# A gate with padded weights, queries of seven heads in one product each, and the steps moved around them

## The chip, the cores and the metric

One core of a Trainium2 chip runs the whole program. The metric is the device time of one execution in microseconds; a kernel's time is the median of its runs.

## The reference

x is (64, 375, 128). Four recurrent steps X = tanh(X W_in + b_in) give outputs tanh((|core| X X) W_out + b_out), which together with tanh(|core0| x x) are averaged and pooled over two neighbouring frames, to h of (64, 187, 128). Then h = h + attn(layernorm(h)), with eight heads:

    scores = einsum('bnd,hde,bme->bhnm', input, Q, input); w = softmax(scores)
    out    = einsum('bhnd,hdk->bhnk', einsum('bhnm,bmd->bhnd', w, input), V)

and h = h + ffn(layernorm(h)). The ffn sends each token to the one of eight experts with the largest logit (logits = xf @ gate_w.T, top_k with K=1, so its weight after softmax is 1), and adds a shared expert with gelu. All is float32.

## The kernel before

Batches are worked in 32 pairs; a pair has 2 x 187 = 374 token columns, features on partitions. The program is a software pipeline of 34 iterations, each of 12 steps (n = 0 to 11), written out by hand for each engine (`step`, run by `iterations`, with a hardware loop of two pairs for most of it). In one iteration `it` the engines work on five pairs: a = it+2 is in the mixer (16 products of 374 columns, `mixer`), b = it+1 gets its pooling, first layernorm and queries, c = it its scores and softmax, d = it-1 the turning back of the attention output, the merge and the second layernorm, and e = it-2 the gate, the choice of expert, the rank of each row and the scatter of rows into lists by expert. Behind the iterations come the shared expert over all tokens (L1201, L1217) and then 101 tiles of 128 rows with their expert (L1313, L1325).

Order on an engine is program order; engines meet by semaphores, each named for what it counts. PE (TensorE) does products and transposes, DVE (VectorE) the maxima of the scores, copies out of PSUM and layernorm, ACT (ScalarE) tanh, exponentials and copies, POOL (GpSimd) squares (L532), sums of the mixer's outputs (L580), roots (L550, L565) and scatters (L536), SP the plain DMAs. PSUM is full: four banks (pT0_ps, pT1_ps, pv_ps, d_ps), two for scores, one for the mixer (mix_ps), one (b_ps) shared in turn by transposes, queries and values of a pair. A mixer product waits until ACT has read the one before it in the bank, a query until DVE has copied the one before.

What the change touches:

- `xnT` holds the normed input of a pair in the order main 128 of batch 0, 59 tails of both, main 128 of batch 1, so that scores can take either batch's 187 keys in one piece. A query (`queries`, L1098 and L1099) is two products, over the 2 x 128 mains and the 2 x 59 tails. Even heads are put out as main, tail and odd heads as tail, main, so that both heads' tails lie side by side for the scores (`scores_of`).
- The gate (L1281): three products with a 128x128 block of `xn2T` as weights and the 128x8 gate moving, at n = 0 of e; DVE copies the logits (L906), chooses at n = 2 (`choose`, L826 to L842), PE ranks at n = 4 (`rank`), DVE places at n = 5 (`place_rows`), POOL scatters one tile at n = 7 and two at n = 10.
- The second layernorm of d: `merge` and statistics at n = 7, POOL's root at n = 8, the scaling at n = 9 (L944), its transposes at n = 10 (L1275), the copy `xn2T` by DVE at n = 11 (L955).
- `xnT` is copied by ACT at n = 6 (L670), behind the tanh of the mixer's product 8.
- The weighted sum (`weighted`, L1168, L1172) runs at n = 3 and n = 9 over four strips of 32 columns of the array: heads 4g to 4g+3, each with weights of 32 columns, to partitions 0, 32, 64 and 96.

## Time and profile before

| what | value |
|---|---|
| median of three runs | 1549.77 us (1549.43 to 1549.98) |
| the profiled execution's own time | 1549.68 us |
| its span, first to last instruction | 1547.9 us |
| mean granted clock of TensorE | 0.998 |
| PE busy | 1519.9 us, 98% |
| DVE / ACT / POOL busy | 1015.9 / 931.2 / 867.4 us |

Busy times are of the whole span; the engines work on different pairs at the same time. A matmul's length in the timeline reaches to its modelled end, so lengths of neighbours overlap; starts don't. An idle time is given in brackets with what ended it.

### The profile page before, as it was taken

The page shows a single profiled execution, that of the slowest core. Times are in us where ns is not written, and L with a number is a line of the kernel's source. Part 1 is how long each engine was busy: PE and PEld are TensorE (multiplying, and loading weights), DVE is VectorE, ACT ScalarE, POOL GpSimd, SP SyncE. Part 2 cuts the span into 40 slices and gives each one's busy share as a digit, 9 for nine tenths or more (in the row PEclk, how much of TensorE's full clock was granted, in tenths as well). Part 3 has the DMA queues.
Part 4 walks back from the last instruction along what each step waited for, and adds up shares of the span by engine and source line. Part 5 has one row for each costly group of instructions (what it writes and reads, how often), then busy time and mean ns, then how long its engine had stood idle before and what let it go on. Part 6 is the DMA issues. An engine that isn't in the chain of part 4 may idle for free.

```text
span 1547.9 us, 39518 instructions
## 1 busy us (share of the span) xinstructions
PE 1519.9 (98%) x11309; PEld 1280.6 (83%) x11310; DVE 1015.9 (66%) x2935; ACT 931.2 (60%) x2131; POOL 867.4 (56%) x1079
## 2 busy tenths in 40 slices
PE   6999999999999999999999999999999999999997
PEld 2788888888888888888888888888787799999997
DVE  4567777677777777777677777678411147777775
ACT  4666666666666666666666666665433345555553
POOL 4555666665666665666665666662220026666665
PEclk9999999999999999999999999999999999999999
DMA  3001000011000011000011000001374423333332
GB/s 128 11 21 36 26 27 27 27 36 35 25 25 27 27 36 35 25 25 27 25 38 35 25 25 27 26 30 52 116 218 126 111 57 46 48 48 47 48 47 28
DMA packets 88128, 71.57 MB, mean 46 GB/s; under 512 B 10112, under 2 KB 79744, under 8 KB 87936
## 3 DMA queue, kind: packets, MB, share of 16 engines
q1 hardware_dynamic: 69616, 57.48, 12.9%
q0 software_dynamic: 17872, 13.01, 5.8%
q8 instruction: 35, 0.57, 0.2%
q10 hardware_dynamic: 576, 0.27, 0.1%
q14 instruction: 29, 0.24, 0.1%
HBM read 39.28 MB, written 32.10 MB: 46 GB/s over the span
## 4 chain that ended last, share of the span: by engine, by line
PE 96%; DVE 2%; ACT 1%; issue 0%; DMA 0%; POOL 0%; POOLq 0%; SPq 0%; ACTq 0%; DVEq 0%
PE side_ps L1066 16%; PE score_ps L1130 15%; PE side_ps L1098 7%; PE bank L1313 6%; PE score_ps L1313 6%; PE bank L1217 5%; PE bank L1150 5%; PE bank L1066 5%; PE side_ps L1099 3%; PE bank L1168 3%; PE bank L1325 3%; PE side_ps L1325 3%; PE score_ps L1201 3%; PE side_ps L1201 3%; PE bank L1172 3%; PE bank L1151 2%
## 5 line engine op out<-in xcount | busy, mean ns | idle before, releaser
L532 POOL TENSOR_TENSOR sq<-xl 128x374 f32<-128x374 f32 x240 | 194.4, 810 | 209.6 <-ACT xl L643 209.1
L1130 PE MATMUL score_ps<-xnT,wide 128*128 128x187 f32 x1512 | 305.2, 324 | 0.0
L902 DVE TENSOR_REDUCE neg_max<-score_ps 128x2 f32<-128x374 f32 x378 | 204.9, 542 | 133.0 <-PE score_ps L1130 123.9
L1130 PEld LDWEIGHTS score_ps<-xnT,wide 128*128 128x128 f32 x1512 | 244.3, 188 | 38.8 <-issue 0.6
L815 DVE COPY wide<-side_ps 128x374 f32<-128x374 f32 x253 | 138.2, 546 | 120.0 <-PE side_ps L1099 114.0
L643 ACT ACTIVATE xl<-side_ps,b_in_sb 128x374 f32<-128x374 f32 x248 | 142.0, 573 | 105.6 <-PE side_ps L1066 102.6
L580 POOL TENSOR_TENSOR z_sum<-z_sum,z 128x374 f32<-128x374 f32 x192 | 186.3, 994 | 12.9 <-ACT z L643 12.8
L678 ACT ACTIVATE wide<-score_ps,neg_max 128x187 f32<-128x187 f32 x378 | 136.5, 414 | 44.2 <-DVE neg_max L902 44.0
L615 POOL DMA_INDIRECT out_rows<-h_raw,tile_ids x76 | 118.9, 1564 | 78.4 <-DVE h_raw L1034 65.1
L1066 PE MATMUL side_ps<-xl,w_in_sb 128*128 128x374 f32 x372 | 155.0, 498 | 0.1
L1098 PE MATMUL side_ps<-xnT,q_sb 128*128 128x256 f32 x506 | 151.2, 380 | 0.6 <-ACT xnT L670 0.6
L678 ACT ACTIVATE prob<-score_ps,neg_max 128x187 f32<-128x187 f32 (+1 forms) x378 | 136.2, 414 | 22.4 <-DVE neg_max L902 22.3
L609 POOL CAST tile_ids<-z 128x1 int32<-128x1 f32 x101 | 77.1, 763 | 125.9 <-DMA z<-sorted_rows 101.2
L536 POOL DMA_INDIRECT sorted_rows<-rows,place_i x96 | 102.3, 1066 | 79.2 <-DVE place_i L861 44.7
L653 ACT ACTIVATE pT<-bank 128x374 f32<-128x374 f32 x128 | 62.2, 486 | 101.8 <-PE bank L1151 101.7
L1098 PEld LDWEIGHTS side_ps<-xnT,q_sb 128*128 128x128 f32 x506 | 89.0, 190 | 31.7 <-ACT xnT L670 0.8
L1066 PE MATMUL side_ps<-sq,w_out_c 128*128 128x374 f32 x256 | 105.7, 495 | 4.1 <-DVE sq L801 2.7
L1313 PE MATMUL bank<-xn,up_w 128*128 128x128 f32 x808 | 106.8, 275 | 0.0
L1099 PEld LDWEIGHTS side_ps<-xnT,q_sb 128*128 128x128 f32 x506 | 95.6, 189 | 13.5
L1313 PE MATMUL score_ps<-xn,up_w 128*128 128x128 f32 x808 | 106.7, 275 | 0.0
L643 ACT ACTIVATE z<-bank,b_out_sb 128x374 f32<-128x374 f32 x128 | 73.2, 572 | 55.4 <-PE bank L1066 55.2
L1066 PE MATMUL bank<-sq,w_out_c 128*128 128x374 f32 x256 | 102.2, 481 | 0.6 <-DVE sq L801 0.6
(179 smaller groups left out, 3392.6 us busy)
## 6 DMA issues: line engine op xcount, KB each, us to landing
xin<-in_xT SPq DMA_DIRECT2D x31, 374.0 KB, 3.1
z<-sorted_rows SPq DMA_DIRECT2D x101, 66.0 KB, 1.8
xn2T_store<-xn2T SPq DMA_DIRECT2D x32, 187.0 KB, 2.9
sq<-xn2T_store SPq DMA_DIRECT2D x31, 192.0 KB, 2.5
h_store<-rows SPq DMA_DIRECT2D x32, 128.0 KB
wide<-in_w SPq DMA_DIRECT2D x16, 256.0 KB, 3.8
w_sb<-in_w SPq DMA_DIRECT2D x1, 2048.0 KB, 9.4
h_store<-rows SPq DMA_DIRECT2D x32, 59.0 KB
```

The lines of the kernel that those rows point to most:

```text
L532: gp.tensor_tensor(sq[i][:, h, :], xl[i][:, h, :], xl[i][:, h, :], ALU.mult).then_inc(s["squared"], 1)
L580: gp.tensor_tensor(z_sum[:, h, :], left[:, h, :], right[:, h, :], ALU.add)\
L615: gp.indirect_dma_start(out, bass.IndirectOffsetOnAxis(ap=tile_ids[n % RES][:, :], axis=0), res[n % RES][:, :], None, bounds_check=ROWS - ...
L643: act.activation(dst[:, h, :], mix_bank(a, u)[:, 0:FRAMES], ACT.Tanh, bias=bias[:, i:i + 1])\
L678: e = act.activation(prob[hp % 2][0:score_rows(n), row, half * HALF:half * HALF + TOK], scores_in(c, n)[:, t, :], ACT.Exp, bias=neg_max[0: ...
L815: dve.tensor_copy(qx[p][:, j // 2, :, HALF * (j % 2):HALF * (j % 2) + HALF], src).then_inc(s["qx_ok"], 1)
L902: dve.tensor_reduce(neg_max[0:score_rows(n), n % 4, :], scores_in(c, n), AX.X, ALU.max, negate=True)\
L1066: pe.matmul(mix_bank(a, u)[:, 0:FRAMES], w[:, i, :], rhs[:, h, :], start=True, stop=True)\
L1098: pe.matmul(out[:, :, main:main + 128], q_sb[:, j, :], mains_of(xnT[p][:, :]), start=True, stop=True)
L1099: pe.matmul(out[:, :, tail:tail + M1], q_sb[:, j, :], tails_of(xnT[p]).rearrange("p (b n) -> p b n", b=2), start=True, stop=True)\
L1130: v = pe.matmul(out[:, t, :], q, xnT[p][:, half * HALF:half * HALF + TOK], start=True, stop=True)
L1313: m = pe.matmul(up_ps[2 * i + n % 2][:, c * 128:c * 128 + 128], up_w[n % SLOTS][:, i, c * 128:c * 128 + 128], xgT[n % 2][:, :], start=True ...
```

## The change

The gate has its weights and its moving part exchanged: the gate's 128x8 is padded with zeros to 128x32 (`gate_pad`) and stands as weights three times, in three strips of the array, with 128 columns of `xn2T` moving. The logits come out turned, 96x128, in the free columns of pv_ps; DVE copies them (`lgT`), PE turns them back with one transpose into d_ps, and DVE chooses straight from PSUM. The steps from the second layernorm on are set later: merge and statistics n = 8, root n = 10, scaling n = 11, transposes n = 0 of the next iteration, copy by ACT n = 1, gate n = 3 ahead of the weighted sum, copy n = 4, turning back and choice n = 5, rank n = 6, placing and first scatter n = 7, second scatter n = 10, third scatter n = 2 of the next iteration. SP stores a pair's rows behind that copy.

The queries of heads 1 to 7 are one product over 374 columns. For it the input is kept in two orders: DVE makes three copies within SBUF (`turned_copies`, at n = 6 ahead of everything else), so that both "main, tail" and "tail, main" of both batches can be read at an even distance. Head 0 stays as it was, and comes ahead of the mixer's product 9. ACT copies the normed input ahead of its tanh of product 8. Each query of heads 1 to 7 waits for the copies too, and up to five waits stand ahead of the gate.

```diff
xn = sb("xn", [128, RT, D])
-xnT = [sb(f"xnT{i}", [128, 2 * MAIN2]) for i in range(2)]
+xnT_all = [sb(f"xnT{i}", [128, 2 * COLS]) for i in range(2)]
+xnT = [x[:, TOK:TOK + 2 * MAIN2] for x in xnT_all]
 QX = HEADS * COLS
...
 xn2T = sb("xn2T", [128, PADDED])
-logits = sb("logits", [128, RT, E])
+gate_pad = sb("gate_pad", [128, 32])
+lgT = sb("lgT", [32 * RT, 128])
 top = sb("top", [128, RT, 8])
...
     def step(it, par):
-        a, b, d, e = it + 2, it + 1, it - 1, it - 2
+        a, b, d, e, f = it + 2, it + 1, it - 1, it - 2, it - 3
         for n in range(STEPS):
...
                       .then_inc(s["x_squared"], 1)
-            if n == 8 and runs(d):
+            if n == 10 and runs(d):
                 wait_apart(gp, s["mean2"], d * RT + RT, s["filled"])
...
                       .then_inc(s["z_added"], 1)
+            if n == 2 and runs(f):
+                scatter_rows(2, 1 - par)
             if n == 7 and runs(e):
...
             if n == 10 and runs(e):
-                for t in range(1, RT):
-                    scatter_rows(t, par)
+                scatter_rows(1, par)
...
+    scatter_rows(2, (PAIRS - 1) % 2)
     gp.wait_ge(s["pad_ok"], 1)
...
+    def xnT_copy(b, par):
+        wait(act, s["xn_tr"], b + 1)
+        act.activation(xnT[1 - par][:, 0:COLS], b_ps[:, 0:COLS], ACT.Copy).then_inc(s["xnT_ok"], 1)
     def step(it, par):
-        a, b, c, d = it + 2, it + 1, it, it - 1
+        a, b, c, d, e = it + 2, it + 1, it, it - 1, it - 2
         for n in range(STEPS):
...
                                ACT.Copy).then_inc(s["pTB_ok"], 1)
+            if n == 6 and runs(b) and not alone(b):
+                xnT_copy(b, par)
             if runs(a) and m != 1:
...
                                scale=1.0 / (2 * (LAYERS + 1))).then_inc(s["h_out"], 1)
-            if n == 6 and runs(b):
-                wait(act, s["xn_tr"], b + 1)
-                act.activation(xnT[1 - par][:, 0:COLS], b_ps[:, 0:COLS], ACT.Copy).then_inc(s["xnT_ok"], 1)
+            if n == 6 and alone(b):
+                xnT_copy(b, par)
             if runs(c):
...
                 mixer_tanh(a, 4 * hp + 1 + m)
+            if n == 1 and runs(e) and not last_pair(e):
+                wait(act, s["xn2_tr"], e + 1)
+                wait(act, s["xn2T_stored"], e * 16)
+                act.activation(xn2T[:, :], d_ps[:, 0:PADDED], ACT.Copy).then_inc(s["xn2T_ok"], 1)
             if runs(a) and n in (7, 8):
...
+    def turned_copies(b, p):
+        wait(dve, s["xnT_ok"], b + 1)
+        x = xnT[p]
+        dve.tensor_copy(xnT_all[p][:, 0:M1], x[:, 128:TOK])
+        dve.tensor_copy(xnT_all[p][:, M1:TOK], x[:, 0:128])
+        dve.tensor_copy(x[:, COLS:COLS + M1], x[:, TOK:MAIN2]).then_inc(s["xnT_twice"], 1)
     def qx_copy(b, j, p):
...
-        wait_apart(dve, s["logits_ok"], e + 1, s["gp_const"])
+        wait_apart(dve, s["lg_tr"], e + 1, s["gp_const"])
-            dve.max(top[:, t, :], logits[:, t, :]).then_inc(s["top_ok"], 1)
+            dve.max(top[:, t, :], d_ps[:, 32 * t:32 * t + E]).then_inc(s["top_ok"], 1)
         wait_apart(dve, s["top_ok"], e * RT + RT, s["gp_const"])
         for t in range(RT):
...
                 add_shared(ADDED.index((it, n)))
+            if n == 6 and runs(b) and not alone(b):
+                turned_copies(b, 1 - par)
             if m == 0 and runs(q):
...
                    .then_inc(s["max_ok"], 1)
-            if n == 1 and runs(e):
-                wait(dve, s["gate_mm"], e + 1)
-                dve.tensor_copy(logits[:, :, :], d_ps[:, 0:RT * E].rearrange("p (t e) -> p t e", t=RT))\
-                   .then_inc(s["logits_ok"], 1)
             if n == 0 and runs(c):
                 qx_copy(c, 7, par)
+            if n == 1 and last_pair(e):
+                dve.wait_ge(s["xn2_tr"], PAIRS)
+                dve.wait_ge(s["xn2T_stored"], (PAIRS - 1) * 16)
+                dve.tensor_copy(xn2T[:, :], d_ps[:, 0:PADDED]).then_inc(s["xn2T_ok"], 1)
             if n == 1 and runs(b):
...
                 values_copy(c, par)
-            if n == 2 and runs(e):
-                choose(e)
             if n == 3 and runs(b):
...
                 weighted_copy(1)
+            if n == 4 and runs(e):
+                wait(dve, s["gate_mm"], e + 1)
+                dve.tensor_copy(lgT[:, :], pv_ps[0:32 * RT, COLS:COLS + 128]).then_inc(s["lgT_ok"], 1)
             if n == 4 and runs(b):
...
             if n == 5 and runs(e):
+                choose(e)
+            if n == 7 and runs(e):
                 place_rows(e, par)
+            if n == 6 and alone(b):
+                turned_copies(b, 1 - par)
             if n >= 6 and runs(b):
                 qx_copy(b, n - 6 + (n > 9), 1 - par)
-            if n == 7 and runs(d):
+            if n == 8 and runs(d):
                 merge(d, 1, 1 - par)
-            if n == 7 and runs(d):
+            if n == 8 and runs(d):
                 wait(dve, s["h2_ok"], d * 2 + 2)
                 layernorm([h2[1 - par][:, t, :] for t in range(RT)], st2, mv2, "stat2", "mean2", d)
-            if n == 9 and runs(d):
+            if n == 11 and runs(d):
                 wait(dve, s["rstd2_ok"], d + 1)
...
                                       rstd2[:, t:t + 1], ALU.subtract, ALU.mult).then_inc(s["xn2_ok"], 1)
-            if n == 11 and runs(d):
-                wait(dve, s["xn2_tr"], d + 1)
-                wait(dve, s["xn2T_stored"], d * 16)
-                dve.tensor_copy(xn2T[:, :], d_ps[:, 0:PADDED]).then_inc(s["xn2T_ok"], 1)
+            if isinstance(it, int) and (it, n) == (0, 11):
+                dve.wait_ge(s["attn_weights"], 48)
+                dve.tensor_copy(gate_pad[:, 0:E], gate_sb[:, :]).then_inc(s["gate_ready"], 1)
...
             wait(pe, s["oT_ok"], {3: a * 2 - 5, 7: a * 2 - 4, 11: a * 2 - 4, 15: a * 2 - 3}[u])
+            if u == 7:
+                wait(pe, s["lgT_ok"], a - 3)
         if outer:
...
                 pe.wait_ge(s["mix_act"], PAIRS * 16)
-        out = query_bank(b, j)[:, 0:COLS].rearrange("p (b n) -> p b n", b=2)
-        tail, main = (128, 0) if j % 2 == 0 else (0, M1)
-        pe.matmul(out[:, :, main:main + 128], q_sb[:, j, :], mains_of(xnT[p][:, :]), start=True, stop=True)
-        pe.matmul(out[:, :, tail:tail + M1], q_sb[:, j, :],
-                  tails_of(xnT[p]).rearrange("p (b n) -> p b n", b=2), start=True, stop=True)\
-          .then_inc(s["qx_mm"], 1)
+        if j == 0:
+            out = query_bank(b, j)[:, 0:COLS].rearrange("p (b n) -> p b n", b=2)
+            pe.matmul(out[:, :, 0:128], q_sb[:, j, :], mains_of(xnT[p][:, :]), start=True, stop=True)
+            pe.matmul(out[:, :, 128:TOK], q_sb[:, j, :],
+                      tails_of(xnT[p]).rearrange("p (b n) -> p b n", b=2), start=True, stop=True)\
+              .then_inc(s["qx_mm"], 1)
+            return
+        wait(pe, s["xnT_twice"], b + 1)
+        tokens = (xnT[p].rearrange("p (b n) -> p b n", b=2) if j % 2 == 0 else
+                  xnT_all[p][:, :].rearrange("p (b n) -> p b n", b=2))[:, :, 0:TOK]
+        pe.matmul(query_bank(b, j)[:, 0:COLS].rearrange("p (b n) -> p b n", b=2), q_sb[:, j, :], tokens,
+                  start=True, stop=True).then_inc(s["qx_mm"], 1)
...
           .then_inc(s["pT_tr"], 1)
+    def gate(e, a):
+        wait(pe, s["gate_ready"], 1)
+        wait(pe, s["xn2T_ok"], e + 1)
+        wait(pe, s["oT_ok"], e * 2 + 3 if not isinstance(e, int) or e + 1 < PAIRS else PAIRS * 2)
+        wait(pe, s["lgT_ok"], e)
+        if runs(a):
+            wait(pe, s["mix_act"], a * 16 + 4)
+        else:
+            pe.wait_ge(s["mix_act"], PAIRS * 16)
+        for t in range(RT):
+            g = pe.matmul(pv_ps[32 * t:32 * t + 32, COLS:COLS + 128], gate_pad[:, :],
+                          xn2T[:, t * 128:t * 128 + 128], start=True, stop=True)
+        g.then_inc(s["gate_mm"], 1)
+    def logits_T(e):
+        wait(pe, s["lgT_ok"], e + 1)
+        wait(pe, s["attn_ok"], e * 2 + 3 if not isinstance(e, int) or e + 1 < PAIRS else e * 2 + 2)
+        pe.transpose(d_ps[:, 0:32 * RT], lgT[:, :], ident[0:32 * RT, 0:32 * RT]).then_inc(s["lg_tr"], 1)
...
         wait(pe, s["chosen_ok"], e + 1)
-        wait(pe, s["attn_ok"], e * 2 + 3 if not isinstance(e, int) or e + 1 < PAIRS else e * 2 + 2)
         pe.matmul(d_ps[:, 0:RT * E + E].rearrange("p (t e) -> p t e", e=E), before[:, :], chosen[:, :, :],
...
                 queries(c, 7, par)
+            if n == 0 and runs(e):
+                wait(pe, s["xn2_ok"], e * RT + RT)
+                three_transposes(lambda t: d_ps[:, t * 128:t * 128 + 128],
+                                 lambda t: rows[par][:, t, 0:D], s["xn2_tr"])
             if n == 1 and runs(c):
...
                 if runs(e):
-                    wait(pe, s["logits_ok"], e + 1)
+                    wait(pe, s["xn2T_ok"], e + 1)
                 heads_T(d, 0)
...
                 pooled_T(b)
-            if n == 4 and runs(e):
-                rank(e)
+            if n == 3 and runs(e):
+                gate(e, a)
             if n == 3 and runs(d):
                 weighted(d, 1, 1 - par, a)
-            if n == 6 and runs(d):
-                wait(pe, s["next_ok"], d)
-                heads_T(d, 1)
+            if n == 5 and runs(e):
+                logits_T(e)
             if n == 7 and alone(b):
...
                 weighted(c, 0, par, a)
+            if n == 6 and runs(b) and not alone(b):
+                queries(b, 0, 1 - par)
             if m < 2 and runs(a):
                 mixer(a, 4 * hp + 1 + m)
+            if n == 6 and runs(e):
+                rank(e)
+            if n == 7 and runs(d):
+                wait(pe, s["next_ok"], d)
+                heads_T(d, 1)
             if runs(b) and n == (6 if alone(b) else 5):
                 normed_T(b)
-            if n == 6 and runs(b) and not alone(b):
-                queries(b, 0, 1 - par)
             if n == 9 and runs(b):
...
                 tails_T(q, two)
-            if n == 10 and runs(d):
-                wait(pe, s["xn2_ok"], d * RT + RT)
-                three_transposes(lambda t: d_ps[:, t * 128:t * 128 + 128],
-                                 lambda t: rows[1 - par][:, t, 0:D], s["xn2_tr"])
-            if n == 0 and runs(e):
-                wait(pe, s["xn2T_ok"], e + 1)
-                for t in range(RT):
-                    g = pe.matmul(d_ps[:, t * E:t * E + E], xn2T[:, t * 128:t * 128 + 128],
-                                  gate_sb[:, :], start=True, stop=True)
-                g.then_inc(s["gate_mm"], 1)
...
```

## Rows read from the trace of the kernel before

**Rows 1.** The page, part 1: engine, busy us, share of the span, instructions.

```profile
PE 1519.9 (98%) x11309; PEld 1280.6 (83%) x11310; DVE 1015.9 (66%) x2935; ACT 931.2 (60%) x2131; POOL 867.4 (56%) x1079
```

**Rows 2.** Windows of one steady pair: busy us of each engine, granted clock, DMA share.

```profile
674.79:707.99 33.20, 33.20 (x245) 27.10 (x244) 24.01 (x77) 22.33 (x54) 21.51 (x28) 1.00 0.10 29
```

**Rows 3.** Timeline, the gate: start us, length us, engine, line, operation, output from input.

```profile
677.35 0.73 PE L1281 MATMUL bank<-gate_sb,xn2T 128*128 128x8 f32 x6
...
677.93 0.87 PE L1130 MATMUL score_ps<-xnT,wide 128*118 128x187 f32 x4
...
678.65 0.38 PE L1150 MATMUL bank<-ident,prob 128*128 128x128 f32 x2
```

**Rows 4.** Timeline of PE, a weighted sum.

```profile
650.28 0.80 PE L1130 MATMUL score_ps<-xnT,wide 128*128 128x187 f32 x4
651.00 0.53 PE L1168 MATMUL bank<-pT,xv 128*32 128x187 f32 x8
651.35 0.50 PE L1172 MATMUL bank<-pT,xv_tail 118*32 118x187 f32 x8
651.67 0.50 PE L1168 MATMUL bank<-pT,xv 128*32 128x187 f32 x8
```

**Rows 5.** Timeline of PE, one query.

```profile
658.45 0.49 PE L1071 MATMUL bank<-ident,oT 128*128 128x128 f32 x3
658.77 0.79 PE L1066 MATMUL side_ps<-xl,w_in_sb 128*128 128x374 f32 x2
659.40 0.59 PE L1098 MATMUL side_ps<-xnT,q_sb 128*128 128x256 f32 x2
659.84 0.38 PE L1099 MATMUL side_ps<-xnT,q_sb 128*128 128x118 f32 x2
660.05 0.80 PE L1130 MATMUL score_ps<-xnT,wide 128*118 128x187 f32 x4
```

**Rows 6.** Timeline of DVE, the choice of experts, first row and the one behind.

```profile
682.09 0.29 DVE L828 MAX8 top<-logits 128x8 f32<-128x8 f32 x3
...
683.57 0.55 DVE L897 COPY pT<-bank 128x374 f32<-128x374 f32 x1
```

**Rows 7.** Timeline of ACT and POOL around the normed input.

```profile
690.40 0.72 ACT L678 ACTIVATE prob<-score_ps,neg_max 128x187 f32<-128x187 f32 x2
...
691.21 0.57 ACT L643 ACTIVATE xl<-side_ps,b_in_sb 128x374 f32<-128x374 f32 x1
...
691.86 0.81 POOL L532 TENSOR_TENSOR sq<-xl 128x374 f32<-128x374 f32 x1 [0.31 <-ACT xl L643]
```

**Rows 8.** Timeline of DVE, second merge and layernorm, first row and the one behind.

```profile
695.52 0.22 DVE L784 RECIPROCAL rden<-bank 128x12 f32<-128x12 f32 x1
...
697.58 0.51 DVE L902 TENSOR_REDUCE neg_max<-score_ps 128x2 f32<-128x374 f32 x1
```

**Rows 9.** Groups by form: line, engine, operation, shapes, count, busy us, mean ns, idle.

```profile
L821 DVE COPY oT<-bank 128x118 f32<-128x118 f32 x64 | 17.3, 271 | 0.0
```

**Rows 10.** Timeline, scalings beside a square; then line 944: ns min/median/max.

```profile
700.64 1.41 DVE L944 TENSOR_SCALAR rows<-rows,mv,rstd 128x128 f32<-128x128 f32 x3
...
700.91 0.80 POOL L532 TENSOR_TENSOR sq<-xl 128x374 f32<-128x374 f32 x1
...
L944 DVE TENSOR_SCALAR rows<-rows,mv,rstd x96: 330/382/1017, 103.0 to 1103.8; 128x128 f32<-128x128 f32 x96
```

**Rows 11.** Timeline of PE, last rank product.

```profile
1113.82 1.46 PE L1201 MATMUL score_ps<-sq,sw_sb 128*128 128x384 f32 x4
...
1116.40 0.18 PE L1185 MATMUL bank<-chosen,before 128*128 128x32 bf16 x1
```

**Rows 12.** Timeline of DVE and POOL where a pair ends.

```profile
707.87 0.55 DVE L815 COPY wide<-side_ps 128x374 f32<-128x374 f32 x1 [0.72 <-PE side_ps L1099]
...
708.29 1.01 POOL L580 TENSOR_TENSOR z_sum<-z_sum,z 128x374 f32<-128x374 f32 x1
...
708.34 0.55 DVE L955 COPY xn2T<-bank 128x384 f32<-128x384 f32 x1
```

More of the change, by code:

```diff
@@ L824, in choose @@
             def choose(e):
[L826 removed]
+                wait_apart(dve, s["lg_tr"], e + 1, s["gp_const"])
                 for t in range(RT):
[L828 removed]
+                    dve.max(top[:, t, :], d_ps[:, 32 * t:32 * t + E]).then_inc(s["top_ok"], 1)
                 wait_apart(dve, s["top_ok"], e * RT + RT, s["gp_const"])
                 for t in range(RT):
[L831 removed]
+                    dve.max_index(top_i[:, t, :], top[:, t, :], d_ps[:, 32 * t:32 * t + E]).then_inc(s["topi_ok"], 1)
                 wait(dve, s["topi_ok"], e * RT + RT)
@@ L952, in step @@
                     if n == 11 and runs(d):
-                        wait(dve, s["xn2_tr"], d + 1)
-                        wait(dve, s["xn2T_stored"], d * 16)
-                        dve.tensor_copy(xn2T[:, :], d_ps[:, 0:PADDED]).then_inc(s["xn2T_ok"], 1)
+                        wait(dve, s["rstd2_ok"], d + 1)
+                        wait(dve, scattered[1 - par], (d - 1 + par) * (RT * 8))
+                        for t in range(RT):
+                            dve.tensor_scalar(rows[1 - par][:, t, 0:D], h2[1 - par][:, t, :], mv2[:, t, 0:1],
+                                              rstd2[:, t:t + 1], ALU.subtract, ALU.mult).then_inc(s["xn2_ok"], 1)
+                    if isinstance(it, int) and (it, n) == (0, 11):
+                        dve.wait_ge(s["attn_weights"], 48)
+                        dve.tensor_copy(gate_pad[:, 0:E], gate_sb[:, :]).then_inc(s["gate_ready"], 1)
             iterations(dve, step)
@@ L1152, in probs_T @@
                   .then_inc(s["pT_tr"], 1)
+            def gate(e, a):
[7 more added lines that the diff above has]
+                    pe.wait_ge(s["mix_act"], PAIRS * 16)
+                for t in range(RT):
+                    g = pe.matmul(pv_ps[32 * t:32 * t + 32, COLS:COLS + 128], gate_pad[:, :],
[5 more added lines that the diff above has]
+                pe.transpose(d_ps[:, 0:32 * RT], lgT[:, :], ident[0:32 * RT, 0:32 * RT]).then_inc(s["lg_tr"], 1)
             def weighted(q, g, p, a):
@@ L1273, in step @@
                         tails_T(q, two)
-                    if n == 10 and runs(d):
-                        wait(pe, s["xn2_ok"], d * RT + RT)
-                        three_transposes(lambda t: d_ps[:, t * 128:t * 128 + 128],
-                                         lambda t: rows[1 - par][:, t, 0:D], s["xn2_tr"])
-                    if n == 0 and runs(e):
-                        wait(pe, s["xn2T_ok"], e + 1)
-                        for t in range(RT):
-                            g = pe.matmul(d_ps[:, t * E:t * E + E], xn2T[:, t * 128:t * 128 + 128],
-                                          gate_sb[:, :], start=True, stop=True)
-                        g.then_inc(s["gate_mm"], 1)
             iterations(pe, step)
```

14 lines of the change are left out of this document (5 added, 9 removed).

## The prediction

> **What bounds the kernel now.** I read the page's first part, then one steady stretch by windows, then the timeline of the tensor engine (PE), then those of the others. PE is busy for 98% of the span [rows 1], and in the 33.20 us between the first xin products of two pairs it is busy for all 33.20, at a granted clock of 1.00, which is the 2.4 GHz level; the vector engine (DVE) is busy 24.01, ScalarE (ACT) 22.33, GpSimd (POOL) 21.51 [rows 2]. All pairs but the first and last few repeat this 33.20. So what PE saves per pair comes off, unless another engine's work, late by its own queue, makes PE wait. Duration is the wrong column for a PE price: a matmul shows its pipelined end. I take the distance from one group's start to the next group's start.
>
> **The gate.** Today three products with the 128x128 normed rows as weights and 8 columns moving: from 677.35 to 677.93 is 0.58, and the scores behind them then last 0.72 to the next start [rows 3] where four passes of 187 columns otherwise take 0.64 (0.32 for two, [rows 4]). So the gate costs 0.58 + 0.08 = 0.66 per pair. The new gate has weights of 32 columns, 128 columns moving, and its three outputs on partitions 0, 32 and 64. The nearest row is the weighted sum: eight passes of 187 columns over four such strips go from 651.35 to 651.67, 0.32, that is two passes' time and not eight [rows 4]. For 128 columns: 0.32 x 128/187 = 0.22. It stands just ahead of the weighted sum, which already pays for the change into strips (the scores ahead of it last 0.72, [rows 4]), so no new change is paid. Bounds: 0.22 side by side, 6 x 0.11 = 0.66 one after another. I take 0.22. The turning back of the logits is one transpose: three take 0.32 (658.45 to 658.77, [rows 5]), so 0.11. The rank product and the transposes of the normed rows only move. Gate: -0.66 + 0.22 + 0.11 = -0.33 per pair.
>
> **The queries.** Head by head 256 columns and 118 columns take 0.44 + 0.21 = 0.65 (659.40 to 660.05); a product over 374 columns takes 0.63 (658.77 to 659.40) [rows 5]. The columns are the same in number; what goes is two passes' fixed part. Rounded starts give 0.02; as some mixer products take 0.64, between 0.005 and 0.02. I take 0.012 x 7 heads = 0.08 per pair. The Trainium skill (TensorE: Matmul & The Clock Gate, section "Wait — 56ns, not 53.3ns?") has a fixed 2.5 ns per matmul in the 2.4 GHz state; by it two passes fewer would be 5 ns a head and 1.1 us in the kernel, where the rows give some 2.7.
>
> **PE's sum**: -0.33 - 0.08 = -0.41 per pair, 33.20 to 32.79, times 32 is -13.1 us.
>
> **What must arrive in time.** I set the start of a pair's xin product to 0 (674.79 in the shown pair) and walk the new order with these distances. A DVE or ACT instruction starts 0.20 after the PE group it reads.
> The transposes of the normed rows now stand at 1.90, ahead of the second xin product. ACT's copy of them (0.48) fits between its tanh of the third product and its copy of the tails, done at 6.4; PE asks for it at 6.7. The gate's copy on DVE delays the normalisation behind it by 0.2; the latter ends at 14.3 and PE's transposes come at 14.7. The choosing of experts now starts at 14.95, after the logits' transpose, and takes 683.57 - 682.09 = 1.48 [rows 6] (plus up to 0.3 if reading PSUM is slower), to 16.4; the rank product waits for it at 17.9: hidden. ACT now makes the normed input ahead of the ninth tanh: its exponentials of step 5 start at 15.61 today (690.40, 0.72 long [rows 7]) and 0.3 earlier in the new order, as PE is; so the input copy runs 15.9 to 16.4, and PE's first query comes at 16.6: margin 0.2. The second merge and second layernorm (697.58 - 695.52 = 2.06 [rows 8]) move to step 8, behind a query copy, and hold DVE 23.6 to 25.7; the maximum of step 9 slips by 1.4, its query copy ends 27.2, PE asks at 27.35: margin 0.15. POOL's place_i wait comes later, its scatter of one tile goes into the next pair's step 2, where it sat idle; SP's stores of a pair come some 5 us later and its next xin load behind them still has 27 us. The extra waits on the queries name a semaphore that is met long before.
>
> **The three copies** (59, 128, 59 columns) are DVE's, in SBUF. Nearest rows: 118 columns out of PSUM take 271 ns [rows 9], 128 columns in SBUF 330 at the least [rows 10], each overlapping its neighbour; together between 0.35 and 0.8, I take 0.45: 16.45 to 16.9. They push the maximum of step 6 from 17.06 to 17.35 and the copy of query 0 to 18.4, which PE needs at 19.1; the tanh behind the exponential ends 19.2, PE's tenth mixer product is at 19.7. Hidden, if nothing holds the copies up.
>
> **Where I add.** At the first and last pair the queries aren't hidden and the copies lie on the way: 2 x 0.4 = 0.8. In the very last iteration the rank product (1116.40 today, behind 2.58 us of shared products from 1113.82, [rows 11]) now comes straight behind the logits' transpose: PE waits 0.2 + 1.5 = 1.7. Margins of 0.15 won't all hold; as an allowance, a fifth of one in each steady pair: 0.03 x 30 = 0.9. Sum: -13.1 + 0.8 + 1.7 + 0.9 = -9.7. The profiled execution took 1549.68 (span 1547.9 and 1.8 around it), 0.09 under the median 1549.77. Forecast 1549.7 - 9.7 = 1540.0; its own range 1536 to 1544.
>
> **Rivals.**
> *The normed rows fall behind POOL's sums (slower).* Today three scalings of 128 columns take 1.41 where POOL's square runs beside them, and single ones of this line go from 330 to 1017 ns [rows 10]: such a one has waited for a whole POOL instruction. The Trainium skill (SBUF — State Buffer, section "Who interferes with whom") says the pair of ports between the two is an exclusive lock and the later one blocks fully; by that rule, too, the order of issue decides. The scalings move to step 11, behind the last query copy. That copy starts at 707.87 and DVE's next at 708.34, while POOL's sums of 1.0 each start at 708.29 [rows 12]. In the new order: query copy 32.64, scalings at 33.10, 33.36, 33.62; POOL has one scatter fewer but the two root instructions more there (1.2 for 1.3), so its sums start at about 33.45. Then the third scaling alone waits, until 34.5, which is 1.7 in the next pair, and PE asks at 1.9: my case. If the sums come 0.1 earlier, two scalings wait, until 2.65: PE loses 0.8 in each pair, -9.7 + 0.8 x 30 = +14.3: 1564. The point from which it decides is the second scaling's start against the first sum's. If it falls so in every other pair, 1552.
> *The copies fall behind POOL's square (same).* The square of the ninth product starts at 17.07 today (691.86), 0.08 after its tanh (691.21 + 0.57); that tanh was ahead of the input copy and is now behind it [rows 7]. New: tanh ends 16.87, square 16.95, the last copy is issued 16.7. If choosing takes 0.3 longer it waits until 17.8; step 6's maximum then slips to 18.2, tanh to 20.0, and PE waits 0.35 per pair: -9.7 + 0.35 x 30 = +0.8: 1550.5.
> *Small waits everywhere*: half of the 0.41 goes back, -6.6 + 2.5: 1545.6. For it: margins of 0.15 at three places; against it: PE shows no wait in a steady pair now.
> *The change doesn't do what it says*: the three gate products run one after another. +0.44 x 32 = +14.1: 1554. Against it speaks the weighted sum, which has the same shape of weights.
>
> **Chances.** Forecast 0.58; small waits 0.12; copies behind the square 0.12; rows behind the sums 0.13 (0.08 in all pairs, 0.05 in half); no side by side 0.05. Faster by over 0.2% (3.1 us, about what a measurement tells from no change): 0.58 + 0.12 = 0.70. Within 0.2%: 0.12 + 0.05 = 0.17. Slower: 0.08 + 0.05 = 0.13. Range 1536 to 1552: out are 0.13 above and some 0.04 below.
>
> **What would show it.** In the timeline of PE: six gate passes from start to next start 0.22 ahead of the weighted sum; a query in 0.63; 32.8 between two pairs' first xin products. PE's idle time ahead of the transposes of rows, released by the scalings (line of the step 11 normalisation), would show the first rival; DVE's turned copies at over 0.5 us each the second; score or mixer products that wait for ACT, the third. I am wrong if the pair is longer than 33.0.

## The result and the profile after

The changed kernel takes 1615.4 us (median of 4 runs, 1614.3 to 1616.1) where the kernel before took 1549.6 (4 runs beside them): ratio 1.042, 95% interval 1.041 to 1.044. The forecast was 1540.0 with a range of 1536 to 1552. The change makes the kernel 4.2% slower, and the prediction had the wrong sign.

The page of the changed kernel, part 1 (answers [rows 1]), its chain of waits by engine, and the window of one steady pair (answers [rows 2]; columns as there):

```profile
PE 1531.4 (95%) x10893; PEld 1203.5 (75%) x10894; DVE 1103.3 (68%) x3002; ACT 927.4 (58%) x2162; POOL 876.2 (54%) x1079
...
PE 82%; DVE 13%; issue 4%; ACT 1%; DVEq 0%; DMA 0%; POOL 0%; POOLq 0%; SPq 0%; ACTq 0%
```

```profile
674.85:710.20 35.35, 33.66 (x232) 24.66 (x231) 27.30 (x79) 22.15 (x55) 21.88 (x28) 1.00 0.09 27
```

A pair now takes 35.24 and 35.36 in turn, 35.29 on average, where it took 33.20. The clock is 1.00 as before. PE has 1.7 us without work in each pair, and DVE is busy 27.30 instead of 24.01: it holds instructions that last longer, not many more of them. In the profiled execution (span 1612.5 against 1547.9) 56.2 us are lost up to the last pair's xin product and 8.5 behind it.

Where PE waits. Timeline of the changed kernel, PE, where a steady pair begins:

```profile
674.85 0.80 PE L1097 MATMUL side_ps<-xin,w_in_sb 128*128 128x374 f32 x2
675.48 0.80 PE L1167 MATMUL score_ps<-xnT,wide 128*128 128x187 f32 x4
676.12 0.79 PE L1137 MATMUL side_ps<-xnT,q_sb 128*128 128x374 f32 x2
678.54 0.55 PE L1102 MATMUL bank<-ident,rows 128*128 128x128 f32 x3 [1.63 <-DVE rows L980]
678.92 0.79 PE L1097 MATMUL side_ps<-xin,w_in_sb 128*128 128x374 f32 x2
```

From the query's start to the next start it is 2.42 where 0.63 is the work: PE waits 1.8 for DVE's scalings of the normed rows, and it does so in every pair. The same place one pair on, all engines' timeline, rows of DVE and POOL and the transposes that wait (the xin product starts at 710.20):

```profile
709.67 1.09 POOL L538 DMA_INDIRECT sorted_rows<-rows,place_i  x1 [0.20 <-issue]
710.08 0.55 DVE L838 COPY wide<-side_ps 128x374 f32<-128x374 f32 x1 [0.71 <-PE side_ps L1137]
...
710.54 3.27 DVE L980 TENSOR_SCALAR rows<-rows,mv,rstd 128x128 f32<-128x128 f32 x3
710.79 1.91 POOL L582 TENSOR_TENSOR z_sum<-z_sum,z 128x374 f32<-128x374 f32 x2
...
712.66 0.80 POOL L534 TENSOR_TENSOR sq<-xl 128x374 f32<-128x374 f32 x1
...
713.87 0.55 PE L1102 MATMUL bank<-ident,rows 128*128 128x128 f32 x3 [1.60 <-DVE rows L980]
```

Read it by the lengths. The three scalings last 3.27 together, against 1.41 in [rows 10]. One by one they are 2.26, 0.84 and 0.33: the first is issued 0.25 before the first sum starts and ends only when both sums are over, the second stands beside the square, the third goes free. The instructions of line 980 (min, median, max in ns), and who waited for them (us, times):

```profile
L980 DVE TENSOR_SCALAR rows<-rows,mv,rstd x96: 332/836/2415, 110.8 to 1169.5; 128x128 f32<-128x128 f32 x96
...
  PEld bank L1102: 64.0, 30
  PE bank L1102: 46.2, 29
```

The wait stands in two rows, since PE's weight load waits first; the two overlap.

The second place is step 6, the choosing of experts and the three turned copies behind it:

```profile
692.19 0.98 POOL L582 TENSOR_TENSOR z_sum<-z 128x374 f32<-128x374 f32 x1 [0.22 <-ACT z L647]
692.68 0.52 DVE L856 CAST top_f<-top_i 128x3 f32<-128x3 uint32 x1
...
693.55 0.18 DVE L831 COPY xnT<-xnT 128x59 f32<-128x59 f32 x1
693.64 0.89 POOL L534 TENSOR_TENSOR sq<-xl 128x374 f32<-128x374 f32 x1 [0.47 <-ACT xl L647]
693.65 0.22 DVE L832 COPY xnT<-xnT 128x128 f32<-128x128 f32 x1
693.78 0.80 DVE L833 COPY xnT<-xnT 128x59 f32<-128x59 f32 x1
694.50 0.53 DVE L922 COPY pT<-bank 128x374 f32<-128x374 f32 x1
```

The third copy is as small as the first and lasts 0.80 instead of 0.18, until POOL's square is over (694.53). Ahead of it the cast of line 856, a part of the choosing, lasts 0.52 and ends just behind POOL's sum (693.17). In the kernel before POOL was idle there, and the same cast was short:

```profile
683.03 0.17 DVE L833 CAST top_f<-top_i 128x3 f32<-128x3 uint32 x1
```

So choosing takes 1.86 (691.69 to 693.55) where it took 1.48, and the copies are issued later by that much. The third place is step 8, where the second merge now stands. DVE's timeline there, and POOL's:

```profile
700.78 0.22 DVE L799 RECIPROCAL rden<-bank 128x12 f32<-128x12 f32 x1
701.03 0.36 DVE L801 TENSOR_TENSOR attn<-bank,rden 128x192 f32<-128x192 f32 x1
701.42 0.75 DVE L808 TENSOR_TENSOR rows<-h_res,attn 128x192 f32<-128x192 f32 x1
...
703.23 0.51 DVE L922 COPY pT<-bank 128x374 f32<-128x374 f32 x1
```

```profile
700.02 1.93 POOL L582 TENSOR_TENSOR z_sum<-z_sum,z 128x374 f32<-128x374 f32 x2
701.92 0.92 POOL L534 TENSOR_TENSOR sq<-xl 128x374 f32<-128x374 f32 x1
```

The addition of line 808 lasts 0.75 here, where its counterpart in the kernel before had a mean of 0.36; merge and layernorm take 2.45 (700.78 to 703.23) instead of 2.06 [rows 8]. DVE's query copy comes later by that, and PE's next query waits for it: from the mixer product ahead of that query to the score product behind it are 1.60 (703.84 to 705.44, the last rows of PE below), where the kernel of the run "The square waits", with this layernorm in its old step, has 1.37.

The gate does what the change says. PE's timeline: the gate ahead of the first weighted sum, then a weighted sum without a gate:

```profile
685.75 0.31 PE L1202 MATMUL bank<-xn2T,gate_pad 128*32 128x128 f32 x3
685.79 0.35 PE L1226 MATMUL bank<-pT,xv 128*32 128x187 f32 x1
685.89 0.29 PE L1202 MATMUL bank<-xn2T,gate_pad 128*32 128x128 f32 x3
...
687.38 0.90 PE L1097 MATMUL side_ps<-xl,w_in_sb 128*128 128x374 f32 x2
```

```profile
702.43 0.53 PE L1226 MATMUL bank<-pT,xv 128*32 128x187 f32 x8
...
703.84 0.90 PE L1097 MATMUL side_ps<-xl,w_in_sb 128*128 128x374 f32 x2
704.70 0.90 PE L1137 MATMUL side_ps<-xnT,q_sb 128*128 128x374 f32 x2
705.44 0.80 PE L1167 MATMUL score_ps<-xnT,wide 128*118 128x187 f32 x4
```

With the gate it is 1.63 from start to the next product, without it 1.41: the six passes cost 0.22, and they even run among those of the weighted sum.

### The profile page after: what moved, and what is told of

It is laid out like the page before. It is cut to its first block, busy times and chain, and to the rows that moved or that the text cites. A ratio compares the mean times of both kernels' runs of the same rounds, so it can differ in the third digit from the quotient of the medians.

```text
span 1612.5 us, 39110 instructions
## 1 busy us (share of the span) xinstructions
PE 1531.4 (95%) x10893; PEld 1203.5 (75%) x10894; DVE 1103.3 (68%) x3002; ACT 927.4 (58%) x2162; POOL 876.2 (54%) x1079
## 4 chain that ended last, share of the span: by engine, by line
PE 82%; DVE 13%; issue 4%; ACT 1%; DVEq 0%; DMA 0%; POOL 0%; POOLq 0%; SPq 0%; ACTq 0%
PE side_ps L1097 12%; PE score_ps L1167 11%; PE side_ps L1137 8%; PE bank L1368 6%; PE score_ps L1368 6%; PE bank L1274 5%; PE bank L1097 5%; DVE rows L980 4%; PE bank L1187 4%; PE bank L1380 3%; PE bank L1230 3%; PE side_ps L1380 3%; PE bank L1226 3%; PE score_ps L1258 3%; PE side_ps L1258 3%
## 5 line engine op out<-in xcount | busy, mean ns | idle before, releaser
L534 POOL TENSOR_TENSOR sq<-xl 128x374 f32<-128x374 f32 x240 | 198.0, 825 | 291.4 <-ACT xl L647 290.6
L1167 PEld LDWEIGHTS score_ps<-xnT,wide 128*128 128x128 f32 x1512 | 249.1, 187 | 54.6 <-ACT prob L688 0.6
L1137 PE MATMUL side_ps<-xnT,q_sb 128*128 128x374 f32 x442 | 180.7, 490 | 2.5 <-DVE wide L838 0.8
L1137 PEld LDWEIGHTS side_ps<-xnT,q_sb 128*128 128x128 f32 x442 | 74.4, 189 | 39.7 <-DVE wide L838 23.1
L1368 PEld LDWEIGHTS bank<-xn,up_w 128*128 128x128 f32 x808 | 98.3, 192 | 0.2 <-issue 0.2
L1368 PEld LDWEIGHTS score_ps<-xn,up_w 128*128 128x128 f32 x808 | 98.3, 192 | 0.0
L980 DVE TENSOR_SCALAR rows<-rows,mv,rstd 128x128 f32<-128x128 f32 x96 | 96.4, 1057 | 1.3 <-POOL rstd L567 1.3
```

The lines of the kernel that those rows point to most:

```text
L534: gp.tensor_tensor(sq[i][:, h, :], xl[i][:, h, :], xl[i][:, h, :], ALU.mult).then_inc(s["squared"], 1)
L980: dve.tensor_scalar(rows[1 - par][:, t, 0:D], h2[1 - par][:, t, :], mv2[:, t, 0:1], rstd2[:, t:t + 1], ALU.subtract, ALU.mult).then_inc(s[ ...
L1137: pe.matmul(query_bank(b, j)[:, 0:COLS].rearrange("p (b n) -> p b n", b=2), q_sb[:, j, :], tokens, start=True, stop=True).then_inc(s["qx_m ...
L1167: v = pe.matmul(out[:, t, :], q, xnT[p][:, half * HALF:half * HALF + TOK], start=True, stop=True)
L1368: m = pe.matmul(up_ps[2 * i + n % 2][:, c * 128:c * 128 + 128], up_w[n % SLOTS][:, i, c * 128:c * 128 + 128], xgT[n % 2][:, :], start=True ...
```

## The experiments

Two theories first. A: PE's sum came out as forecast, and what is lost is DVE instructions that wait while POOL runs a sum or a square. B and its later relatives: the place in the order, the extra work on DVE, or the queue of GpSimd costs by itself. The letters are those of the recorded expectations. Ratios are to the kernel before; "pair" is the mean distance between the first xin products of two steady pairs.

**Scalings early.** Merge to step 7, GpSimd's root to step 8, the scalings to step 9; all else as changed.

```diff
-                    if n == 8 and runs(d):
+                    if n == 7 and runs(d):
                         merge(d, 1, 1 - par)
...
-                    if n == 11 and runs(d):
+                    if n == 9 and runs(d):
                         wait(dve, s["rstd2_ok"], d + 1)
```

> The changed kernel (1615.4 us) with the second layernorm back at its old steps: merge and statistics at n = 7, POOL's root at n = 8, scaling at n = 9; everything else as changed. Its trace has a pair every 35.30 us, of which PE waits 1.85 ahead of the transposes of the normed rows for DVE's three scalings, 0.53 at step 7 and 0.24 at step 9. Theory A (the scalings are held by POOL's scatter and the two sums queued behind it): the 1.85 go, the rest stays: 1615.4 - 1.85 x 30 = 1560, between 1555 and 1566. Theory B (the transposes cost PE a wait wherever the scaling stands, because the new place at n = 0 is too early for the chain): over 1590.

1557.1 us, ratio 1.004 (1.003 to 1.005), pair 33.27. Merge, root and scalings back in their old steps are worth 58 of the 66 us lost. The copies are as changed, and the third still lasts 0.80.

**Scalings early, queries in two products, no copies.** As above, and the queries and the query input as in the kernel before.

```diff
+                pe.matmul(out[:, :, main:main + 128], q_sb[:, j, :], mains_of(xnT[p][:, :]), start=True, stop=True)
...
-                    if n == 6 and runs(b) and not alone(b):
-                        turned_copies(b, 1 - par)
```

> As e1_scale_early, and the queries of all heads as two products again, without the three copies: the padded gate and its moved steps alone. Theory A: both places where DVE's two-port instructions meet POOL are gone, what is left is the gate's -0.33 per pair and the 1.7 us at the end: 1549.6 - 10.6 + 1.7 = 1541, between 1538 and 1546. Theory B (the padded gate or the places of its steps themselves cost PE something): not under 1549.

1544.9, ratio 0.997 (0.995 to 0.998), pair 32.89: the gate with its moved steps gives 0.31 a pair, where 0.33 was forecast.

**No copies, scalings where the change put them.** The second edit alone.

> The changed kernel with the queries as two products again and without the three copies; scaling at n = 11 as changed. Theory A: the 0.53 per pair of step 7 go, 0.08 come back, the wait of 1.85 stays: 1615.4 - 0.45 x 31 = 1601, between 1597 and 1606. If copies and scalings feed each other (DVE's lateness at step 6 carried to step 11), it falls further, under 1590.

1599.0, ratio 1.031 (1.030 to 1.033), pair 34.81. The copies cost 16 us net of what the queries give; the scalings are still 3.38 together.

**Scalings early, copies by ScalarE** behind its tanh of step 6.

```diff
+                    if n == 6 and runs(b):
+                        turned_copies(b, par)
...
+                act.activation(whole[:, 0:M1], x[:, 128:TOK], ACT.Copy)
```

> As e1_scale_early, with the three copies made by ACT behind its tanh of product 8 in place of DVE: same bytes, but no DVE instruction that could be held by POOL. Theory A (it is the hold, not the copies' work): the whole sum of the prediction comes, 1549.6 - 13.1 + 1.7 + 0.8 and a few small waits: 1540, between 1537 and 1546. Theory C (the copies' work in front of step 6's maximum is what costs, on any engine): 1550 to 1560.

1540.9, ratio 0.994 (0.992 to 0.995), pair 32.75: what PE's sum said (32.79).

**The sums wait.** The changed kernel, nothing moved; POOL waits ahead of its step 11 sums until the scalings are done. DVE has the same instructions in the same places.

```diff
+                    if n == 11 and runs(d):
+                        wait_apart(gp, s["xn2_ok"], d * RT + RT, s["filled"])
                     if runs(a) and n in (5, 8, 9, 11):
```

> The changed kernel (1615.4 us, scaling at n = 11) with one wait more: POOL starts its two sums of n = 11 only when DVE's three scalings are done. No instruction is taken away and POOL does them 1 us later. Theory A (the scalings are held by POOL instructions in flight): without the sums the first scaling waits at most for the rest of the scatter, so it takes 0.35 to 0.6 in place of 2.26, all three some 1.1, and PE finds them done: 1615.4 - 1.85 x 30 = 1560, between 1555 and 1573. Theory B (they are late because they stand behind the last query copy): no gain, 1610 or more.

1563.0, ratio 1.008 (1.006 to 1.010), pair 33.47. Timeline of this kernel, DVE's scalings and POOL around them:

```profile
681.88 0.85 DVE L982 TENSOR_SCALAR rows<-rows,mv,rstd 128x128 f32<-128x128 f32 x3
```

```profile
681.00 1.09 POOL L538 DMA_INDIRECT sorted_rows<-rows,place_i  x1 [0.20 <-issue]
683.04 1.91 POOL L584 TENSOR_TENSOR z_sum<-z_sum,z 128x374 f32<-128x374 f32 x2 [0.95 <-ACT xl L649]
```

This row decides: the same scalings, issued in the same scatter, take 0.85 when no sum stands ready behind it. A scatter by itself doesn't hold them up, and neither does the place.

**Scatter away.** The scatter of the second tile goes from step 10 to the next pair's step 2.

```diff
                     if n == 2 and runs(f):
+                        scatter_rows(1, 1 - par)
                         scatter_rows(2, 1 - par)
```

> The changed kernel with the scatter of n = 10 set behind, to n = 2 of the next pair, beside the third. Behind POOL's root there are then the two sums at once, 1.1 earlier, and no scatter in front of them. Theory A: DVE's first scaling, issued in the middle of the sums, waits for both to end (1.0 in place of 2.26), the others for nothing or for one square: PE waits 0 to 0.9 in place of 1.85, so 1560 to 1585. If the scatter played no part, in holding or in time, over 1600.

1580.4, ratio 1.019 (1.018 to 1.021), pair 34.06. With the scatter gone the sums, too, start earlier against the scalings. These are 0.91, 0.34 and 0.95: the first waits for the sum then running, the second gets in, the third meets the square. None waits for two sums.

**The square waits.** Scalings early, and POOL waits for the turned copies ahead of the square of step 6.

```diff
+                    if n == 6 and runs(b) and runs(a) and not alone(b):
+                        wait_apart(gp, s["xnT_twice"], b + 1, s["filled"])
                     if runs(a) and m == 0 and not squared_by_dve(a):
```

> e1_scale_early (1557.1 us, copies by DVE) with one wait more: POOL starts its square of the ninth product at n = 6 only when DVE's three copies are done. Theory A (the third copy is held by that square, 800 ns for 59 columns, and step 6's maximum with it): the 0.53 per pair go, 1557.1 - 0.53 x 30 = 1541, between 1539 and 1546. Theory C (the copies' own work in front of the maximum): 1552 or more.

1541.6, ratio 0.994 (0.992 to 0.996), pair 32.75. The instructions of the third copy in this kernel (min, median, max ns):

```profile
L835 DVE COPY xnT<-xnT x32: 183/184/188, 38.0 to 1043.1; 128x59 f32<-128x59 f32 x32
```

**Both wait.** The changed kernel with both of POOL's waits, nothing moved or undone.

> The changed kernel with both waits on GpSimd: its sums of step 11 wait until the three scalings are done, and its square of the ninth mixer product waits until the three turned copies are done. Nothing of the change is undone or moved. Theory A (two collisions on the ports between DVE and GpSimd are all that the change ran into, and they add): the sums' wait alone gave a steady pair of 33.47 and 1563.0 us; the copies' 0.5 us goes too, so the pair is 32.9 to 33.0 and the time 1545 to 1549, the third copy takes under 200 ns and the three scalings 340 ns each. What is left over 32.79 is the late merge and layernorm (0.24 a pair in the changed kernel). Theory B (a later place costs by itself, whoever holds the ports: one collision hides behind the other): pair 33.2 or more and time over 1554.

1551.3, ratio 1.000 (0.9995 to 1.001), pair 33.02, copies and scalings at full speed:

```profile
L984 DVE TENSOR_SCALAR rows<-rows,mv,rstd x96: 335/340/345, 113.2 to 1107.5; 128x128 f32<-128x128 f32 x96
```

```profile
L837 DVE COPY xnT<-xnT x32: 181/183/186, 38.6 to 1052.3; 128x59 f32<-128x59 f32 x32
```

Two waits on GpSimd, without any other edit, take 64 us off. The pair is just above what theory A had (32.9 to 33.0), and the time is 2 us above its bound. I had left out the two ends: behind the last pair's xin product it is 545.2 against 541.1, and from the first pair's xin product to the fourth's it is 2.6 longer.

**Scalings ahead of the query copy.** In the changed kernel they go ahead of the query copy in step 11, 0.94 us earlier against the sums (1.19 ahead of them instead of 0.25).

```diff
+                    if n == 11 and runs(d):
+                        wait(dve, s["rstd2_ok"], d + 1)
...
                     if n >= 6 and runs(b):
                         qx_copy(b, n - 6 + (n > 9), 1 - par)
```

> The changed kernel (1615.4 us) with DVE's three scalings still in step 11 but ahead of the last query copy instead of behind it, so 0.5 us earlier, beside POOL's scatter and well before the two sums; POOL's order is as changed. Theory A (a scaling issued while only the scatter runs goes at once, 340 ns as in e5_sums_wait; it is the sums behind it that hold it): three scalings in 0.85, PE's wait of 1.85 goes, 1560, between 1556 and 1575. Theory D (the scatter holds the scalings too, until its end, and the sums are next): scalings of over 1 us, 1600 or more.

1624.2, ratio 1.047 (1.046 to 1.049), pair 35.49: slower, and a miss of theory A. The time is theory D's, its reason isn't: the scatter doesn't hold the first two scalings. Timeline of this kernel, DVE, then POOL:

```profile
681.18 3.22 DVE L967 TENSOR_SCALAR rows<-rows,mv,rstd 128x128 f32<-128x128 f32 x3 [0.26 <-POOL rstd L567]
```

```profile
681.25 1.09 POOL L538 DMA_INDIRECT sorted_rows<-rows,place_i  x1 [0.20 <-issue]
682.37 1.91 POOL L582 TENSOR_TENSOR z_sum<-z_sum,z 128x374 f32<-128x374 f32 x2
```

The first two take 0.35 and 0.34. The third is issued 0.67 before the sums start and still ends behind both (2.7). The query copy now stands behind it, so PE waits ahead of its next query product, not ahead of the transposes: 2.60 from the score product's start to the query's (682.39 to 684.99), where that takes 0.64.

**A gap ahead of the sums.** A small fill by GpSimd (128x64, 0.17) between scatter and sums.

```diff
+                    if n == 11:
+                        gp.memset(spare[:, :], 0.0)
```

> The changed kernel with a small fill of a spare 128x64 tile on POOL ahead of the two sums of n = 11, so that they start some 0.1 to 0.3 us later than the scatter's end and 0.4 to 0.6 behind the first scaling's issue. Theory E (the first scaling loses to a sum only when that is queued within some 0.36 us of its issue): the first takes 340 ns, the second meets a sum: PE waits 0.8 to 1.0 in place of 1.85: 1583 to 1595. Theory F (any POOL instruction standing ready behind the scatter wins over the waiting scaling): the fill and the sums all go first, 1615 or a little more.

1620.8, ratio 1.045 (1.043 to 1.047), pair 35.40; the first scaling is still 2.36. So the wait isn't bound to the sum being the very next instruction behind the scatter. The gap came out smaller than planned: the sums start 0.34 behind the first scaling's issue, inside the 0.36 of theory E, so this run doesn't test that theory. The run before does: its third scaling lost to sums that start 0.67 later.

**Scalings first, no scatter.** The last two moves together: ahead of the query copy, and the scatter away.

> The changed kernel with the three scalings ahead of the last query copy in step 11 (which alone gave 35.49 a pair, 1624 us, third scaling 2.7 us) and with GpSimd's scatter of the second tile moved from step 10 to the next pair's step 2, so that no scatter stands in front of the sums when the scalings are issued. Theory F (a scaling issued while a scatter runs and a sum stands ready behind it waits for scatter and sums; without the scatter the issue order decides as the skill has it): the scalings are issued before the sums or during one of them, none takes over 1.1 us, the score product's wait of 1.96 in each pair goes, pair 33.4 to 33.9, time 1559 to 1575. Theory G (the two sums, one behind the other, keep the ports together, scatter or not): one scaling takes 1.8 to 2.3 us, pair 34.3 or more, time over 1585.

1590.0, ratio 1.026 (1.024 to 1.027), pair 34.36. DVE's timeline of this kernel, then POOL's:

```profile
694.75 2.21 DVE L967 TENSOR_SCALAR rows<-rows,mv,rstd 128x128 f32<-128x128 f32 x3
```

```profile
694.71 1.91 POOL L582 TENSOR_TENSOR z_sum<-z_sum,z 128x374 f32<-128x374 f32 x2
```

The scalings are 1.01, 1.02 and 0.34: the first is issued 0.05 after the first sum and waits for that one, the second for the second sum. So none crosses two sums (theory F's mark), but the time is theory G's. (The wait that the expectation puts to the score product is that of the query product behind it.) The reason: I had not seen that the sums, too, come earlier when the scatter is gone. It is the wait by single instructions that the prediction's first rival described.

**The ends kept.** Scalings early, copies by ScalarE, but no copies and the old queries at the first and last pair, and one of the shared products moved from ahead of the logits' turning back to behind it, so that it fills PE's wait for the last rank product.

```diff
-                    if n == 6 and runs(b):
+                    if n == 6 and runs(b) and not alone(b):
                         turned_copies(b, par)
```

> e4_early_act_copies (1540.9 us) with the two ends mended: the first and the last pair take their queries as two products without copies, and the last iteration does a shared product between the logits' turning back and the rank product (which PE waits 1.61 for in e4's trace). The steady pair stays at 32.75. 1540.9 - 1.6 - 0.7 to 2.0: 1538, between 1536.5 and 1539.5. If what the ends cost lies elsewhere, 1540 to 1541.

1539.5, ratio 0.993 (0.991 to 0.995), pair 32.75: 0.7% faster than the kernel before, 4.7% faster than the changed one.

## Why the prediction was wrong, step by step

*PE's sum* was right to 0.04. The gate's passes cost 0.22 as forecast; the logits' transpose takes 0.085 to the next start (0.11 forecast); a query over 374 columns takes 0.629 against 0.644, 15 ns less and not 12. Where no collision makes PE wait, the pair is 32.75 (three runs); forecast 32.79. Two small misses stand in it: the gate gave 0.31 and not 0.33, the joined queries with what goes with them 0.14 (32.89 to 32.75) and not 0.08.

*The step that failed is "What must arrive in time"*, with the rule under its first rival. It walked DVE's queue with lengths that an instruction has alone, and let POOL delay only one that is issued after POOL's has started. The starts came out within 0.1 of what was worked out: scalings 0.34 behind the xin product (0.31 forecast), sums at 0.59 (0.66). But the first scaling doesn't go free beside the scatter; it waits for scatter and both sums, 2.26. I expected only the third to wait, until 1.7; all are done at 3.61 and PE asks at 1.9. The rival "The normed rows fall behind POOL's sums" had the right place at a chance of 0.13, and its condition was all but met: the sums start 0.25 behind the first scaling, where 0.35 was forecast and the second scaling would have followed at 0.26. But by it the first scaling goes free and PE loses 0.8; the first waited too, and the runs show 1.82. Nor is the start of the sums the point that decides: in the run with the scalings first, one that was issued 0.67 ahead of them still lost.

The Trainium skill (SBUF — State Buffer, section "Who interferes with whom") has the ports of the two engines under an exclusive lock that blocks the later one fully. That an instruction waits fully, the lengths of 0.80 and 2.26 agree with; that the order of issue decides, the recorded starts don't: the scaling issued 0.25, and in another run 0.67, ahead of the sum lost. The measurement decides, so a recorded start of POOL can't be taken as the moment from which it holds the ports.

*The copies* were treated as a rival that excludes the first. Both happened. The copy's wait is that rival's mechanism, and its condition (choosing takes 0.3 longer) was met, with 0.38. But that wasn't the reading of PSUM: 0.35 of it is the cast that stood beside a sum, one more collision that the walk had left out. Making the square wait is worth 33.47 - 33.02 = 0.45 a pair; 0.35 was forecast.

*The margin of 0.15 at step 9* was a third collision of the same kind: the addition in the merge came beside a sum. Merge and layernorm took 0.39 more, and PE lost 0.23 there. No run takes this collision away alone: that the margin would have held without it is worked out (0.39 - 0.15 = 0.24), not shown.

The runs split the pair's loss: 35.29 as changed, 33.47 when the sums wait (1.82 for the scalings), 33.02 when the square waits too (0.45 for the copies), 32.75 where merge and scalings are also back in their old steps (0.27, by PE's rows the loss at step 9). The cast's collision stays in all of them, since choosing moved to step 5, and PE doesn't wait for it there. Of the 64.6 us between the two profiled spans, 56.2 arise up to the last pair's xin product, nearly all in the steady pairs, with 2.09 more each. The 8.5 behind it are split by the same runs: it is 549.6 as changed, 545.6 when the sums wait, 545.2 when the square waits too, 544.5 where no collision makes PE wait, and 541.1 in the kernel before.

*The ends* were under-sized. Without the waits for DVE it is 544.5 behind the last xin product against 541.1: 3.4, where I had 1.7 for the rank product and 0.4 for the last copies. The rank product's own wait was right, as PE's timeline of the kernel with ScalarE's copies shows (1.7 forecast):

```profile
1109.18 0.25 PE L1216 MATMUL bank<-ident,lgT 96*128 96x96 f32 x1
1111.04 0.19 PE L1248 MATMUL bank<-chosen,before 128*128 128x32 bf16 x1 [1.61 <-DVE chosen L873]
```

With the ends kept it is 543.3; what the remaining 2.2 are I didn't settle.

*The chances.* Three margins hung on the same two engines: 0.09 between the second scaling's start and the sums (33.36 and 33.45), 0.25 between the last copy and the square (16.7 and 16.95), and the 0.15 at step 9. I gave the forecast 0.58 as if each failed alone, and all three places collided. The rows at hand had warned: scalings of 330 to 1017 ns [rows 10].

## What to carry to other kernels

When SBUF-to-SBUF work of DVE is moved, lay its new place against POOL's sums and squares, and price every overlap up to the end of POOL's whole run of ready instructions, not only of the one that is running: that is the worst that these runs show. If the overlap can't be avoided, let POOL wait for DVE where POOL has slack (two such waits were worth 64 us here), or give the copy to ScalarE. Margins that depend on one shared resource fail together, so their costs add and their chances don't multiply.

## What the runs showed of the hardware

A scaling that is issued while a scatter of GpSimd runs takes 0.34 if no sum is ready behind it, and 2.3 to 2.8 if one is, even 0.67 us ahead of the sum's recorded start, and with a fill of 0.17 between. In that same run the one issued 0.93 ahead of the sum still went free (0.34). Without a scatter in front, DVE mostly gets in between two of POOL's instructions: between two sums in the run with both moves (1.01 and 1.02), and between a sum and a square in the kernel before (0.39). But not always. In the changed kernel one addition of the merge, issued while a sum ran and 1.3 after the last scatter's end, waited for that sum and for the square behind it, 1.64 in place of 0.36. DVE's timeline, then POOL's:

```profile
135.73 1.64 DVE L808 TENSOR_TENSOR rows<-h_res,attn 128x192 f32<-128x192 f32 x1
```

```profile
134.46 1.92 POOL L582 TENSOR_TENSOR z_sum<-z_sum,z 128x374 f32<-128x374 f32 x2
136.34 0.80 POOL L534 TENSOR_TENSOR sq<-xl 128x374 f32<-128x374 f32 x1
```

It happens once in that kernel, and once, with 1.84, in the one with both waits. So a wait over two instructions isn't bound to a scatter, though each of the 28 long scalings of the changed kernel was issued beside one. That GpSimd claims the ports for what stands ready behind a scatter is my guess from these lengths; what decides who gets in stays open.

The granted clock fell around 40 us in the changed kernel (0.77 over 4 us), in the one with ScalarE's copies (0.73), in the one with both waits (0.64), in the one with the ends kept (0.61) and in the other kernels with turned copies, but for the one in which the sums wait, where it fell earlier (0.52 from 23 to 30 us). It didn't fall in the kernel before or in the two without copies. Each is one profiled execution. Windows of the kernel before, then of the one with the ends kept:

```profile
30.00:38.00 8.00, 4.87 (x17) 2.48 (x18) 5.17 (x14) 3.39 (x7) 3.01 (x4) 1.00 0.00 1
38.00:42.00 4.00, 4.00 (x20) 3.00 (x19) 1.83 (x4) 2.49 (x5) 2.16 (x3) 1.00 0.01 4
```

```profile
30.00:38.00 8.00, 5.05 (x17) 2.64 (x18) 5.17 (x14) 3.20 (x7) 3.01 (x4) 0.98 0.00 1
38.00:42.00 4.00, 4.00 (x12) 2.68 (x12) 0.84 (x3) 1.74 (x4) 1.00 (x2) 0.61 0.02 4
```

A granted clock of 0.61 over 4 us means that most of the stretch ran at the 1.2 GHz level: 12 instructions instead of 20, and 4 x 0.39 = 1.6 us lost. PE had been busy 5.05 of the 8 us ahead of it, and 4.87 in the kernel before, where nothing fell. Busy time ahead doesn't tell the kernels apart, though: with early scalings and the square waiting it was 4.73, and the clock fell (0.57); without copies and with late scalings it was 5.25, and it didn't. The cause stays open.
